# The last diagonal block of six attention groups in full fp32 instead of split products, with a new order of stages

## The diff under test

In the groups 1 to 6 (four tiles each; group 0 and the two half groups are left as they are) GpSimd adds the high and low parts of the last 128 keys and the last 128 queries back together into plain fp32 (two sums of 128x256), and TensorE multiplies these in fp32: two products of 128 columns instead of six of 256. The sum of the queries goes into an unused part of the score tile of the step before, that of the keys into a new tile. TensorE waits for `own_ready` before that step. GpSimd makes the two sums in the slot before it, after that slot's low parts of the weights. Nearly all tables of slots have new numbers.

```diff
-    PV_AT = [5, 8, 10, 12, 21, 21, 22, 22, 22, 23, 23, 24, 26, 26, 26, 27, 28, 28, 28, 29, 29, 29, 30, 30, 41, 41, 41, 42, 42, 42, 42, 42, 42, 43, 43, 43, 44, 44, 46, 48, 50, 53, 55, 55, 57, 58, 58, 60, 60, 60, 62, 62, 68, 68, ...
-    KT_AT = {1: (5, 5), 2: (12, 17), 3: (25, 31), 4: (36, 36), 5: (44, 45), 6: (51, 53), 7: (66, 66)}
-    V_AT = {0: (0, 1), 1: (4, 9), 2: (20, 23), 3: (34, 39), 4: (44, 46), 5: (49, 52), 6: (61, 68), 7: (141, 149)}
-    FT_AT = [(-2,), (3,), (3,)]
+    PV_AT = [6, 10, 11, 12, 18, 18, 22, 22, 22, 23, 24, 24, 26, 26, 26, 27, 27, 28, 28, 29, 30, 30, 31, 31, 41, 41, 42, 42, 42, 43, 43, 43, 44, 44, 44, 44, 44, 44, 45, 47, 49, 53, 55, 55, 57, 57, 58, 60, 61, 61, 62, 63, 68, 68, ...
+    KT_AT = {1: (4, 6), 2: (12, 13), 3: (27, 31), 4: (36, 36), 5: (44, 44), 6: (50, 52), 7: (65, 69)}
+    V_AT = {0: (0, 1), 1: (6, 7), 2: (17, 23), 3: (38, 42), 4: (45, 45), 5: (46, 53), 6: (63, 72), 7: (181, 185)}
+    FT_AT = [(-3,), (3,), (4,)]
...
+    OWN_AT = [FIRST[J + 1] - 2 for J in range(1, NJ) if GROUPS[J][2] == TG]
...
+        own_k = sb("own_k", [P, KC, P])
...
+        def own_x(J):
+            return st[:, PLACES[FIRST[J + 1] - 2][0] % NR, 0:KC * P].rearrange("p (k c) -> p k c", k=KC)
...
+            def own(J):
+                G = GROUPS[J][0]
+                pool.wait_ge(s_ready, FIRST[J])
+                pool.wait_ge(xT_split, KC * (G + 1))
+                pool.wait_ge(kT_split, KC * (G + 1))
+                x, k = slice(GW - P, GW), slice(GW * (G % GB + 1) - P, GW * (G % GB + 1))
+                n = PLACES[FIRST[J + 1] - 2][0]
+                if n >= NR:
+                    pool.wait_ge(p_split, FILLED[n - NR] + 1)
+                g.tensor_tensor(own_x(J), xT_hi[:, G % NT, :, x].bitcast(f32), xT_lo[:, G % NT, :, x].bitcast(f32), ALU.add).then_inc(own_ready, 1)
+                g.tensor_tensor(own_k[:], kT_hi[:, :, k].bitcast(f32), kT_lo[:, :, k].bitcast(f32), ALU.add).then_inc(own_ready, 1)
...
             for s in SLOTS:
                 for u in P_IN[s]:
                     weights_low(u)
+                if s in OWN_AT:
+                    own(STEPS[s][0])
...
+                if J > 0 and n == TG and diagonal(s) == TG - 1:
+                    pe.wait_ge(own_ready, 2 * J)
+                    r = cols_of(s)
+                    mm(bank[:, r], own_k[:, 0, :], own_x(J)[:, 0, :], start=True, stop=False)
+                    mm(bank[:, r], ident_b[:], mask_b[:, P:], start=False, stop=False)
+                    mm(bank[:, r], own_k[:, 1, :], own_x(J)[:, 1, :], start=False, stop=True).then_inc(s_ready, 1)
+                    return
```

More of the change, by code:

```diff
@@ L113, in attention_channel_mix_block @@
     WARM = (0, 1)
-    PV_AT = [5, 8, 10, 12, 21, 21, 22, 22, 22, 23, 23, 24, 26, 26, 26, 27, 28, 28, 28, 29, 29, 29, 30, 30, 41, 41, 41, 42, 42, 42, 42, 42, 42, 43, 43, 43, 44, 44, 46, 48, 50, 53, 55, 55, 57, 58, 58, 60, 60, 60, 62, 62, 68, 68, 69, 70, 71, 71, 72, 72, 72, 75, 75, 75, 90, 105, 106, 142, 151, 157, 157, 157, 157, 157, 157, 157, 157, 157, 157, 157, 179, 207, 208, 208, 208, 224, 225]
-    MT_AT = [(4,), (17,), (23,), (40,), (44,), (54,), (66,), (72,), (137,)]
-    MB_AT = [(4,), (19,), (23,), (40,), (44,), (54,), (67,), (72,), (147,)]
@@ L117, in attention_channel_mix_block @@
-    STATS_AT = {1: (-1, -1), 2: (2, 3), 3: (8, 10), 4: (30, 30), 5: (38, 39), 6: (43, 43), 7: (60, 60)}
-    APPLY_AT = {1: (1, 1), 2: (4, 5), 3: (17, 17), 4: (32, 33), 5: (40, 40), 6: (44, 44), 7: (61, 61)}
-    XT_AT = {1: (2, 2), 2: (7, 9), 3: (23, 23), 4: (33, 34), 5: (43, 43), 6: (47, 50), 7: (61, 61)}
-    KT_AT = {1: (5, 5), 2: (12, 17), 3: (25, 31), 4: (36, 36), 5: (44, 45), 6: (51, 53), 7: (66, 66)}
-    V_AT = {0: (0, 1), 1: (4, 9), 2: (20, 23), 3: (34, 39), 4: (44, 46), 5: (49, 52), 6: (61, 68), 7: (141, 149)}
@@ L122, in attention_channel_mix_block @@
[L122 to L126, removed]
@@ L127, in attention_channel_mix_block @@
-    END = 512
-    FT_AT = [(-2,), (3,), (3,)]
+    PV_AT = [6, 10, 11, 12, 18, 18, 22, 22, 22, 23, 24, 24, 26, 26, 26, 27, 27, 28, 28, 29, 30, 30, 31, 31, 41, 41, 42, 42, 42, 43, 43, 43, 44, 44, 44, 44, 44, 44, 45, 47, 49, 53, 55, 55, 57, 57, 58, 60, 61, 61, 62, 63, 68, 68, 69, 69, 71, 71, 71, 72, 72, 74, 74, 74, 96, 132, 134, 158, 186, 188, 188, 188, 189, 189, 189, 189, 192, 192, 193, 193, 193, 194, 194, 194, 195, 203, 203]
+    MT_AT = [(4,), (12,), (23,), (40,), (44,), (53,), (66,), (71,), (135,)]
@@ new lines, in attention_channel_mix_block @@
+    MB_AT = [(5,), (16,), (23,), (40,), (44,), (54,), (67,), (72,), (171,)]
+    STATS_AT = {1: (-2, -2), 2: (3, 3), 3: (10, 11), 4: (27, 27), 5: (39, 39), 6: (43, 43), 7: (58, 59)}
+    APPLY_AT = {1: (1, 1), 2: (4, 6), 3: (15, 20), 4: (30, 30), 5: (40, 40), 6: (44, 44), 7: (62, 62)}
+    XT_AT = {1: (2, 2), 2: (7, 10), 3: (23, 23), 4: (31, 32), 5: (43, 43), 6: (48, 49), 7: (62, 62)}
+    KT_AT = {1: (4, 6), 2: (12, 13), 3: (27, 31), 4: (36, 36), 5: (44, 44), 6: (50, 52), 7: (65, 69)}
+    V_AT = {0: (0, 1), 1: (6, 7), 2: (17, 23), 3: (38, 42), 4: (45, 45), 5: (46, 53), 6: (63, 72), 7: (181, 185)}
@@ new lines, in attention_channel_mix_block @@
+    HT_AT = [(16, 22), (28, 28), (34, 35), (50, 52), (58, 58), (67, 70), (100, 112), (192, 192), (195, 196), (272, 273)]
+    MIX_AT = [(22, 22), (28, 28), (35, 38), (52, 52), (58, 60), (70, 71), (121, 121), (194, 194), (201, 203), (279, 279)]
+    KK_AT = [(24, 24), (31, 31), (40, 40), (54, 54), (62, 62), (75, 75), (177, 180), (200, 202), (221, 232), (443, 467)]
+    RR_AT = [(24, 24), (32, 32), (40, 40), (54, 54), (62, 62), (98, 131), (186, 187), (207,), (321,), (476,)]
+    FF_AT = [(25, 25), (33, 34), (41, 41), (56, 56), (68, 68), (106, 125), (191, 191), (386,), (428,), (558,)]
@@ L129, in attention_channel_mix_block @@
+    END = 559
+    FT_AT = [(-3,), (3,), (4,)]
     IDLE = (6, 1, 3, 0, 0)
@@ L263, in attention_channel_mix_block @@
          h_ready, hT_ready, mu_done, mu_r_done, prev_ready, mixed, mix_high, mix_split, k_ready, k_relu,
-         last_mix_split, last_act_split, squared, single_squared, act_high, act_split, r_ready, gate_ready, ff_ready, ff_used, out_ready, last_out_ready) = [sem(n) for n in (
+         own_ready, last_mix_split, last_act_split, squared, single_squared, act_high, act_split, r_ready, gate_ready, ff_ready, ff_used, out_ready, last_out_ready) = [sem(n) for n in (
             "wk_loaded wq_loaded wv_loaded wo_loaded bo_loaded bias_loaded col_loaded warm_ready minus_ready q_taken bias_ready ffn_loaded stored const_ready fold_ready first_ready taken_ready fold_moved fold_split "
@@ L270, in attention_channel_mix_block @@
             "h_ready hT_ready mu_done mu_r_done prev_ready mixed mix_high mix_split k_ready k_relu "
-            "last_mix_split last_act_split squared single_squared act_high act_split r_ready gate_ready ff_ready ff_used out_ready last_out_ready").split()]
+            "own_ready last_mix_split last_act_split squared single_squared act_high act_split r_ready gate_ready ff_ready ff_used out_ready last_out_ready").split()]
         block = ctx.enter_context(nc.Block())
```

## The computation

```python
def attn(y):                       # y = layernorm(x)
    q = (y @ Wq + bq) / sqrt(256);  k = y @ Wk + bk;  v = y @ Wv + bv
    scores = where(causal, einsum('bid,bjd->bij', q, k), -inf)
    return einsum('bij,bjd->bid', softmax(scores), v) @ Wo + bo

def ffn(x):                        # x = layernorm(x)
    x_prev = concatenate([zeros, x[:, :-1]], axis=1)
    xr = mu_r * x + (1 - mu_r) * x_prev;  xk = mu_k * x + (1 - mu_k) * x_prev
    return sigmoid(xr @ W_r.T) * (square(relu(xk @ W_k.T)) @ W_v.T)

x = x + attn(layernorm(x));  x = x + ffn(layernorm(x))
```

## Baseline

| | |
|---|---|
| median of 3 runs | 363.28 us (363.27 to 363.58) |
| the profiled execution | 363.31 us, span 361.2 us |
| TensorE busy | 352.3 us, 98% |
| TensorE weight loads | 323.9 us, 90% |
| VectorE busy | 253.9 us, 70% |
| ScalarE busy | 239.3 us, 66% |
| GpSimd busy | 208.8 us, 58% |
| granted TensorE clock | 9 (0.9 and more of full speed) in all 40 slices |

### One profiled run, no edit

One profiled execution on the slowest core, in us unless ns is written; L12 is line 12 of the kernel. 1 busy time (PEld: TensorE's weight loads), 2 busy tenths in 40 slices (PEclk: granted clock), 3 DMA queues, 4 the chain that ended last, 5 costly groups with the idle time before them and its releaser, 6 DMA issues.

```text
span 361.2 us, 6799 instructions
## 1 busy us (share of the span) xinstructions
PE 352.3 (98%) x2469; PEld 323.9 (90%) x2469; DVE 253.9 (70%) x571; ACT 239.3 (66%) x468; POOL 208.8 (58%) x246
## 2 busy tenths in 40 slices
PE   8999999999999999999999999999999999999995
PEld 6888888989899898899998989989999999989885
DVE  3696888698946786954568786787767558673645
ACT  2446534988758557696655679577368877789572
POOL 3013230568767753489643257687155768699781
PEclk9999999999999999999999999999999999999999
DMA  7700000000012003003000000120000000000001
GB/s 209 227 2 1 2 0 3 0 3 1 2 48 70 1 2 116 3 0 117 1 3 0 2 0 3 32 86 1 3 29 31 1 2 2 30 31 0 31 29 60
DMA packets 11906, 10.66 MB, mean 30 GB/s; under 512 B 1889, under 2 KB 11874, under 8 KB 11874
## 3 DMA queue, kind: packets, MB, share of 16 engines
q1 hardware_dynamic: 10512, 10.23, 8.7%
q10 hardware_dynamic: 1362, 0.01, 0.2%
HBM read 6.04 MB, written 4.19 MB: 28 GB/s over the span
## 4 chain that ended last, share of the span: by engine, by line
PE 79%; DVE 7%; POOL 6%; ACT 4%; issue 3%; ACTq 0%; DVEq 0%
PE W L801 16%; PE W L798 16%; PE W L802 16%; PE O L971 7%; PE O L973 7%; PE O L972 7%; PE W L834 3%; POOL kT_hi L365 3%; DVE mix L714 2%; POOL mix_lo L370 1%; PE O L996 1%; DVE st L679 1%; ACT mix L472 1%; ACT st L453 1%; DVE h_row L700 1%
## 5 line engine op out<-in xcount | busy, mean ns | idle before, releaser
L365 POOL TENSOR_TENSOR p_lo<-st,p_hi 128x512 fp32r<-128x512 f32 (+1 forms) x71 | 80.9, 1156 | 38.6 <-ACT p_hi L417 37.5
L667 DVE TENSOR_TENSOR peak<-peak,W 128x512 f32<-128x512 f32 (+3 forms) x70 | 42.2, 603 | 47.7 <-ACT st L417 47.4
L417 ACT ACTIVATE st<-W 128x512 f32<-128x512 f32 (+1 forms) x79 | 42.5, 537 | 41.5 <-PE W L802 41.4
L971 PE MATMUL O<-v_hi,p_hi 128*128 128x258 f32 x241 | 69.0, 287 | 0.2 <-DVE x_in L689 0.2
L973 PE MATMUL O<-v_hi,p_lo 128*128 128x258 f32 x241 | 68.0, 282 | 0.0
L972 PE MATMUL O<-v_lo,p_hi 128*128 128x256 f32 x241 | 67.7, 281 | 0.0
L801 PE MATMUL W<-xT_lo,kT_hi 128*128 128x512 f32 (+2 forms) x188 | 65.9, 350 | 0.0
L798 PE MATMUL W<-xT_hi,kT_hi 128*128 128x512 f32 (+2 forms) x188 | 64.3, 342 | 0.0
L802 PE MATMUL W<-xT_hi,kT_lo 128*128 128x512 f32 (+2 forms) x188 | 63.3, 337 | 0.0
L453 ACT ACTIVATE st<-st 128x512 f32<-128x512 f32 (+1 forms) x79 | 44.7, 566 | 8.7 <-DVE st L679 8.6
L370 POOL TENSOR_TENSOR mix_lo<-mix,mix_hi 128x512 fp32r<-128x512 f32 (+2 forms) x36 | 40.4, 1149 | 17.5 <-ACT mix_hi L417 17.5
(11 more groups left out here) (144 smaller groups left out, 825.7 us busy)
## 6 DMA issues: line engine op xcount, KB each, us to landing
out_dram<-gate SPq DMA_DIRECT2D x15, 256.0 KB, 2.2
x_in<-in_L_attn_y_all_dram SPq DMA_DIRECT2D x7, 512.0 KB, 4.4
x_in<-in_L_attn_y_all_dram SPq DMA_DIRECT2D x2, 256.0 KB, 5.1
h_row<-in_L_attn_Wk_dram SPq DMA_DIRECT2D x1, 256.0 KB, 3.6
h_row<-in_L_attn_Wq_dram SPq DMA_DIRECT2D x1, 256.0 KB, 4.5
st<-in_L_attn_Wv_dram SPq DMA_DIRECT2D x1, 256.0 KB, 5.5
st<-in_L_attn_Wo_dram SPq DMA_DIRECT2D x1, 256.0 KB, 5.8
mix<-in_L_ffn_W_k_dram SPq DMA_DIRECT2D x1, 256.0 KB, 6.7
```

The lines of the kernel that those rows point to most:

```text
L365: g.tensor_tensor(lo[:, r], score_tile(u), hi[:, r].bitcast(f32), ALU.subtract).then_inc(p_split, 1)
L417: a.activation(dst, src, ACT.Copy, **kw).then_inc(done, 1)
L667: v.tensor_tensor(peak[:, J % 2, r], peak[:, J % 2, r], scores, ALU.max).then_inc(maxed, 1)
L971: mm(o[:, 0:VW], hi[:, r], v_hi[:, j + b, :], start=j + b == 0, stop=False)
```

## Measured

About level: a run takes 0.15% less time than it did.

The kernel after takes 362.72 us (median of 20 executions), the kernel before 363.36 us beside it: a ratio of 0.9985, 95% interval 0.9979 to 0.9992. That is 0.64 us or 0.15% less, within the 0.2% that counts here as no change. Forecast were 361.9 us, 1.4 us less. The span of the core, from its first to its last instruction, is steadier than the time, which adds 1.9 to 3.1 us to it from one execution to the next: it fell from 361.2 us (361.1 to 361.4 in the 18 executions beside the first four experiments) to 360.5 us (360.4 to 360.7 in 20).

What follows compares the result with a forecast made beforehand. The prediction took TensorE to bound the kernel: 363.3 us less 1.4 us for the products, with nothing for GpSimd's sums and zero for the rest of the new order, gave 361.9 us, range 360.5 to 364.0 us.

Steps and rivals of the forecast that it cites:

- TensorE bounds the kernel: Whole run: TensorE is busy for 98% of the span, so work taken from it shortens the run almost one for one.
- 0.24 us per step, 1.4 us for six: Last diagonal step of six groups on TensorE: 0.72 us of split passes become 0.48 us of fp32 products.
- Nothing off for GpSimd's sums: GpSimd's twelve sums, 9.6 us in all: it has room on average, so they were likeliest to cost 0 us.
- The prediction's strongest other side: Dense stretches: GpSimd late with the pair, TensorE stands 0.6 us per group, 3.6 us, giving 365.5 us; chance of slower 0.20.
- The rest of the new order counts zero: Other new slots: can win or lose part of TensorE's 2% idle time; counted zero, spread about 1.5 us.

Runs made afterwards that it cites:

- the first four experiments: Change with old tables, 368.27 us; kernel before with new tables, 364.34; kernel after, split product, sums unread, 364.44; kernel after, group 4's first layernorm in old slots, 364.38.

## Afterwards

### Why the prediction was right in its product and wrong in its sum

**The main cause.** The kernel gained 0.64 us because the fp32 product saves 1.7 us and the new order of stages that came with it costs 1.1 us in waits of TensorE. The kernel before with the new tables of slots alone, without sums and with the split product, took 364.34 us against 363.23, a ratio of 1.0033 (1.0023 to 1.0044), with TensorE busy for the same 352.3 us and idle for 1.1 us more. The forecast of 361.9 us was 0.8 us too low: it missed these 1.1 us, and a product that saved 0.3 us more than forecast hid part of the miss.

**"TensorE bounds the kernel": held.** The work taken from it, six times 0.28 us, came through in full as far as the times tell. With the same order and the same sums on GpSimd, but the split product on TensorE, the kernel took 364.44 us; with the fp32 product 362.72, by the ratios 1.7 us apart.

**"0.24 us per step, 1.4 us for six": too small, but near.** The step went from 0.84 us to 0.56 us, its mask and the slower start of the next matmul counted: 0.28 us, 1.7 us for six. The estimate took two full fp32 products of 128 columns, each at half of one of 256 columns, 0.24 us. In the trace after, the two with the mask between them take 0.48 us, and the next matmul comes 0.08 us later than usual. The six split passes, put at 0.72 us without the mask, take 0.84 us with it.

**"Nothing off for GpSimd's sums": held, in this order only.** With the sums made and unread the kernel took 364.44 us, without them 364.34: 8.9 us of additions on an engine with 58% load cost nothing that can be seen, and in the kernel after TensorE never waited for them. But in the order of before, the same change took 368.27 us against 363.23, 5.0 us more. TensorE waited for the sums 3.4 us in three places, and for VectorE 2.0 us at one point where it had waited 0.9 us before. In none of the three places was GpSimd short of time: it had been idle for 4.44, 6.24 and 1.98 us, held up in its in-order queue by work whose input VectorE or ScalarE had not yet made, with the sums two instructions behind. The prediction's strongest other side, GpSimd late with the pair, was thus real, and the new order is what removes it.

**"The rest of the new order counts zero": the step that failed.** It was worth +1.1 us, known to be open by 1.5 us and set to nothing. A clue was left out. Of the 8.9 us in which TensorE idles before, hardly any lie between 100 and 310 us; they lie in the ramp and at the end. In the middle a new order had little to win, and there it lost 2.3 us; before and behind that stretch it won back 1.2 us.

**Where the 1.1 us lie.** Largest is a wait of 0.79 us at 122.4 us. VectorE's four normalising instructions of one group came to stand beside GpSimd's subtractions and took 1.33, 1.38, 0.82 and 0.55 us; in the kernel before they ran while GpSimd was idle, at 0.41 us each. With GpSimd's four subtractions shortened to 2 columns, and nothing moved, the four took 1.56 us together instead of 3.84, the wait was gone, and the ratio to the kernel before went from 0.9985 to 0.9965 (0.9951 to 0.9978), the core's span from 360.5 to 359.5 us. That this collision causes this wait is shown by the trace. That it is worth 0.7 to 1.0 us is less sure, since the interval of the times is wide and the edit also relieves GpSimd by 4.8 us. Putting that group's layernorm back into its old slots did not help: its instructions were fast again, but too late for TensorE, and the kernel took 364.38 us. The other new waits, of 0.22 to 0.38 us, were not tried; two of them (at 232.2 and 306.3 us) follow layernorm instructions on VectorE of about 1.4 us, which suggests the same cause.

The Trainium skill, in SBUF — State Buffer, section "SBUF: two separate sides", says that VectorE and GpSimd share one pair of ports as an exclusive lock: a GpSimd instruction takes it, and so does a VectorE instruction in a two-port mode or, against a GpSimd instruction that reads SBUF, one with two inputs in SBUF; whichever starts first holds it for the whole instruction. The trace agrees: all 15 normalising instructions of the kernel after that took over 0.6 us had started behind a GpSimd instruction and ended 0.15 us after its end. The trace doesn't name the mode in which they ran.

### What to carry to other kernels

Price a reordering that comes with a change as a term of its own: where the bounding engine hardly waits, new positions can mostly lose, here 2.3 us in the middle of the run and 1.1 us in all, out of 1.7 us saved. Before giving an in-order engine a new task that another waits for, look at what stands in front of it in the queue, not at its load. And where VectorE normalises rows from SBUF to SBUF in fp32, look at what GpSimd does at that moment: the same instruction took 0.41 us or 1.4 us.

### What the runs showed of the hardware

- VectorE's normalising instruction (128x256, fp32, from SBUF to SBUF) took 0.41 us with GpSimd idle, and up to 1.39 us beside GpSimd's subtractions of 128x512 in the kernel after. Five of the 32 for the first layernorm took over 0.6 us in the kernel after, none in the kernel before; of the 32 for the second layernorm it was ten against seven.
- It went by which of the two started first. All 15 slow ones of the kernel after started behind a GpSimd instruction and ended 0.15 us after it. Four others that started 0.10 to 0.37 us ahead of one took 0.41 us; the three of these GpSimd instructions with 128x512 took 1.42 to 1.47 us, where 1.30 is usual. One of the kernel before started 0.03 us ahead of GpSimd's and still took 1.48 us, so very close starts don't tell.
- VectorE's subtraction with one operand in PSUM (128x512) did not care: 0.68 us beside such an instruction of GpSimd, 0.68 us without.
- GpSimd's own sums do this too: the two at 246.6 and 247.3 us stretched two normalising instructions to 0.60 and 0.83 us.
- One fp32 product of 128 columns shows as two records that start 0.11 us apart, and the split matmul behind the pair takes 0.20 us to the next start instead of 0.12. Behind transposes it is 0.20 us as well, but there the last transpose is shorter by as much, 0.03 instead of 0.11 us, so that it costs nothing.
